# A transformer layer with a shared expert and 64 routed experts: the shared expert is taken out of the batch loop

### What is the reference?

```python
def attention(x):                      # x: 8 batches x 512 tokens x 256, 16 heads of 16
    q, k = relu(x @ Wq) / 4, relu(x @ Wk) / 4
    v, u = x @ Wv, silu(x @ Wu)
    kv = einsum('bhlk,bhlv->bhkv', k, v)
    out = einsum('bhlk,bhkv->bhlv', q, kv)
    return (srms_norm(out) * u) @ Wo

def ffn(xf):                           # xf: all 4096 tokens
    scores = softmax(xf @ gate_w.T)
    gate_vals, idx = top_k(scores, 6)  # 6 of 64 experts for each token
    # place of each (token, expert) in the expert's queue; 128 places each, the rest is dropped
    pos = (cumsum(onehot(idx)) - 1)[idx]
    xe = xf[queue]                     # 64 x 128 x 256
    ye = (silu(xe @ w1) * (xe @ w3)) @ w2          # 176 hidden, routed experts
    routed = sum over the 6 of ye * gate_vals
    z = (silu(xf @ sw1.T) * (xf @ sw3.T)) @ sw2.T  # 352 hidden, shared expert, every token
    return routed + z

x = x + layernorm(attention(layernorm(x)))
x = x + layernorm(ffn(layernorm(x)))
```

### Which lines change?

The shared expert leaves the loop. The loop now has four stages without a register: batch i's projections, i-1's attention output, i-2's output norm, logits and choice, i-3's places in the queues. Each batch's normed rows are loaded back from DRAM (`rows_back`) and transposed again for the shared expert. Batches 0 to 2 and the up products of batch 3 stand between the last batches' output products, logits and table products; the down products of batch 3 and all of batches 4 to 7 are cut into steps, 15 experts to a batch, that stand within the experts' steps. The results of batches 0 to 3 go into the first sum as before; those of 4 to 7 stay in SBUF, and the end adds them. The one-hot operands of the queue table are made anew: 24 chosen (token, expert) pairs per partition in place of 64 experts split into 16 high and 8 low places. Three of the experts' PSUM tiles (`xeT`, `hidT`, `ye`) have one bank in place of two.

```diff
@@ SyncE @@
+            def rows_back(b):
+                if b > 0:
+                    sp.wait_ge(S["pe_hx"], 2 * b)
+                sp.wait_ge(S["dma_rows"], 16 * (b + 1))
+                sp.dma_start(xl, token_rows_of(rows, b, D)).then_inc(S["dma_xl"], 16)
...
@@ VectorE, the loop @@
+            def body(i):
+                A, C, R = i - 1, i - 2, i - 3
...
+                if valid(A):
+                    output_lo(A)
+                if valid(R):
+                    onehots(R)
+                if valid(C):
+                    highest(C)
+                if valid(R):
+                    add_table(R)
+                if valid(C):
+                    choose(C)
+                if valid(i + 1):
+                    rows_lo(i + 1)
+
+            for i in range(B):
+                body(i)
...
@@ VectorE, the end @@
-                    nc.vector.tensor_tensor(total[:, room], s0[:, room], s1[:, room], ALU.add).then_inc(S["dve_total"], 1)
+                    add = nc.vector.tensor_tensor(total[:, room], s0[:, room], s1[:, room], ALU.add)
+                    b, h = n * CT // T, n * CT % T
+                    if b >= SOON:
+                        add.then_inc(S["dve_const"], 1)
+                        dve.wait_ge(S["dve_const"], 2 + n - SOON * T // CT)
+                        dve.wait_ge(S["act_z"], 2 * b + 2)
+                        add = nc.vector.tensor_tensor(total[:, room], total[:, room], z_late[:, b - SOON, h:h + CT], ALU.add)
+                    add.then_inc(S["dve_total"], 1)
...
@@ TensorE, the loop @@
+            def body(i):
+                A, C, R = i - 1, i - 2, i - 3
+                if valid(A):
+                    heads(A)
+                if valid(R):
+                    positions(R)
+                if valid(i):
+                    queries(i)
                     for t in range(T):
...
+                        keys_values(i, t)
+                    gates(i, 0)
+                    gates(i, 1)
+                    blocks_kv(i)
+                if valid(A):
+                    output_T(A)
+                if valid(C):
+                    gate_rows_T(C)
+                    logits(C)
+                if i == 0:
+                    rows_T(1)
+                if valid(A):
+                    output_product(A)
+                if valid(i + 1) and i > 0:
+                    rows_T(i + 1)
+                if valid(R):
+                    queue_table(R)
+
+            for i in range(B):
+                body(i)
+
+            heads(B - 1)
+            positions(B - 3)
+            h_rows_T(0)
+            h_up_both(0, 0)
+            output_T(B - 1)
...
+            h_rows_T(3)
+            for j in range(3):
+                h_up_both(3, j)
...
@@ TensorE, the shared expert @@
+            def h_rows_T(b):
+                pe.wait_ge(S["dma_xl"], 16 * (b + 1))
+                for c_ in range(K):
+                    h_free(b, c_)
+                    transposes(xl, c_, h_bank(b, c_), "pe_hx")
+
+            def h_up(b, j, part, k):
+                o, w = CHUNKS[j]
+                if k == 0:
+                    h_free(b, 2 + 2 * j + part)
+                if j == 0 and part == 0:
+                    pe.wait_ge(S["act_xh"], 2 * b + k + 1)
+                    pe.wait_ge(S["dve_xl"], 2 * b + k + 1)
+                cols = slice(part * FS + o, part * FS + o + w)
+                last = product(bank[h_bank(b, 2 + 2 * j + part)][0:w, :], [(parts(s13_hi, s13_lo, ALL, k, cols), parts(x2T_hi, x2T_lo, ALL, k, ALL))],
+                               start=(k == 0), stop=(k == K - 1))
+                if k == K - 1:
+                    last.then_inc(S["pe_up"], 1)
...
@@ TensorE, the experts' steps @@
                     tokens_T(e + 1)
                 if e < E:
                     expert_up(e)
-                if e == 0:
-
-                    down(B - 1)
-                if e == 1:
-                    pe.wait_ge(S["act_z"], 2 * B)
+                for b in range(SOON - 1, B):
+                    at_ = late_step(e, b)
+                    for t in range(T):
+                        if at_ == ((13, 13, 14, 14) if b < SOON else (14, 14, 15, 15))[t]:
+                            h_down(b, t)
+                    if b >= SOON and at_ == 0:
+                        h_rows_T(b)
+                    if b >= SOON and 1 <= at_ <= 12:
+                        h_up(b, (at_ - 1) // 4, (at_ - 1) // 2 % 2, (at_ - 1) % 2)
                 if 1 <= e <= E:
                     hidden_T(e - 1)
                 if e >= 2:
```

More of the change, by code:

```diff
@@ L38 @@
 CHUNKS = [(0, 128), (128, 128), (256, 96)]
[L39 to L41 removed]
+CHOICE = 4096
+J = T * TOPK
 ACC_ROWS = 1 + N + P
[L43 removed]
 WB = 8
@@ L194, in wait_apart, with half, valid, y_bank @@
         def wait_apart(engine, *waits):
-            waits = [(S[n], v if isinstance(v, int) else engine.compute_val(v)) for n, v in waits]
             engine.wait_ge(S["pool_const"], 1)
-            for semaphore, value in waits:
-                engine.wait_ge(semaphore, value)
+            for n, v in waits:
+                engine.wait_ge(S[n], v)
         def tile_of(t):
             return slice(t * P, (t + 1) * P)
-        def at(buffer, b):
-            return buffer[:, b] if isinstance(b, int) else buffer[:, bass.ds(b, 1)].squeeze(1)
+        def half(ap, c_):
+            return ap[:, 2 * c_:2 * c_ + 2, :].rearrange("p t d -> p (t d)")
         def token_rows_of(tensor, b, width):
             first = 1 + b * L
[L212 to L244, removed]
+            return tensor[first:first + L, 0:width].rearrange("(t p) d -> p t d", p=P)
+        def valid(b):
+            return 0 <= b < B
+        ITERATIONS = B + 3
+        def y_bank(b):
+            return 0 if b == B - 1 else 6
+        def rows_bank(b):
+            return 2 if b >= B - 2 else 4
+        def table_bank(b):
+            return 3 if b >= B - 3 else 5
+        H_BANKS = 5
+        def h_bank(b, n):
+            return H_BANKS + (10 * b + n) % 3
         def expert_steps(engine, step, after=2):
@@ L282, in shared_rows_out @@
                 sp.dma_start(token_rows_of(sums[0], b, D), z_sb).then_inc(S["dma_z"], 16)
[L284 to L308, removed]
+            for b in range(B - 2):
+                rows_out(b)
+            rows_back(0)
+            sp.wait_ge(S["pe_kv"], B)
+            sp.wait_ge(S["pe_trx"], 2 * B)
+            load_expert(0)
+            load_expert(1)
+            rows_back(1)
+            sp.wait_ge(S["pool_un"], B)
+            sp.wait_ge(S["pe_out"], 2 * B)
+            load_expert(2)
+            load_expert(3)
+            sp.wait_ge(S["pe_tro"], 2 * B)
+            for e in range(4, 7):
+                load_expert(e)
+            rows_out(B - 2)
+            shared_rows_out(0)
+            rows_back(2)
+            sp.wait_ge(S["pool_x1"], 2 * B)
+            load_expert(7)
+            rows_out(B - 1)
+            shared_rows_out(1)
+            rows_back(3)
+            shared_rows_out(2)
+            rows_back(4)
+            shared_rows_out(3)
             for e in range(WB, E):
@@ L443, in _ @@
-            steps(pool, body)
+            for i in range(ITERATIONS):
+                if valid(i - 2):
+                    output_factors(i - 2)
+                    residual(i - 2)
+                if valid(i - 1):
+                    gates(i - 1)
+                if valid(i - 2):
+                    residual_factors(i - 2)
+                if valid(i + 1):
+                    row_factors(i + 1)
+                if i >= B:
+                    for j in range(3):
+                        hidden_lo(i - B, j)
@@ new lines, in gates, with output_hi @@
+            def gates(b):
+                if b > 0:
+                    act.wait_ge(S["pool_un"], b)
+                for c_ in range(2):
+                    act.wait_ge(S["pe_u"], 2 * b + c_ + 1)
+                    nc.scalar.activation(half(u_sb, c_), bank[c_][:, :], ACT.Silu).then_inc(S["act_u"], 1)
+            def output_hi(b):
+                if b > 0:
+                    act.wait_ge(S["pe_wo"], 2 * b)
+                for c_ in range(K):
+                    act.wait_ge(S["pe_tro"], 2 * b + c_ + 1)
+                    hi_part(oT_hi[:, c_, :], bank[c_][:, :], "act_oT")
@@ new lines, in _ @@
+            output_rows(B - 1, 0)
+            output_rows(B - 1, 1)
+            for c_ in range(2):
+                h_out(0, c_)
+            h_rows_hi(1)
+            h_silu(1, 0)
+            rows_for_experts(B - 1)
+            h_hidden_hi(1, 0)
+            gate_rows(B - 1)
+            h_silu(1, 1)
+            h_hidden_hi(1, 1)
+            exponential(B - 1)
+            h_silu(1, 2)
+            h_hidden_hi(1, 2)
+            for c_ in range(2):
+                h_out(1, c_)
+            h_rows_hi(2)
@@ L705, in xeT_copy @@
+            for j in range(3):
+                h_silu(2, j)
+                h_hidden_hi(2, j)
+            for c_ in range(2):
+                h_out(2, c_)
+            h_rows_hi(3)
```

(215 more changed lines are left out.)

1227 lines of the change are left out of this document (482 added, 745 removed).

### What does the profiler show before the change?

The page is one execution under the profiler, slowest core; times in us unless marked ns, Lnnn a source line. Parts: engine busy times, 40 slices in busy tenths (PEclk is TensorE's granted clock), DMA queues, the critical chain, the costliest instruction groups (busy, mean ns, idle before and its releaser), DMA issues. The chain is left out here.

```text
span 623.7 us, 9784 instructions
## 1 busy us (share of the span) xinstructions
PE 483.5 (78%) x2976; PEld 390.8 (63%) x2976; DVE 322.2 (52%) x963; ACT 307.3 (49%) x674; POOL 312.2 (50%) x295
## 2 busy tenths in 40 slices
PE   2998999999999999994778498987788878892000
PEld 1787788898988889893666375655556556661000
DVE  5254788897888988769698110111011011010895
ACT  5555658647566674643642143444343444441343
POOL 4122333342432334224340548778777778784586
PEclk9999999999999999996979598999998899897555
DMA  9910010101001010006104469999999999977794
GB/s 298 372 45 1 1 44 34 44 35 42 0 34 42 34 42 34 15 29 177 44 2 142 122 182 253 275 255 263 266 245 236 250 271 260 252 161 143 233 314 162
DMA packets 60857, 88.13 MB, mean 141 GB/s; under 512 B 5426, under 2 KB 44308, under 8 KB 60820
## 3 DMA queue, kind: packets, MB, share of 16 engines
q1 hardware_dynamic: 48532, 68.79, 34.5%
q0 software_dynamic: 12288, 18.88, 15.2%
HBM read 61.18 MB, written 26.48 MB: 141 GB/s over the span
## 5 line engine op out<-in xcount | busy, mean ns | idle before, releaser
L1084 DVE TENSOR_TENSOR work<-work,bank 128x176 f32<-128x176 f32 x64 | 21.6, 338 | 192.1 <-ACT work L715 192.1
L462 POOL DMA_INDIRECT sums<-work,scatter_rows x64 | 101.5, 1586 | 34.7 <-issue 12.6
L369 POOL TENSOR_TENSOR small<-small,neg_half 128x4 f32<-128x4 f32 (+1 forms) x40 | 42.3, 1057 | 105.2 <-DVE small L788 89.8
L1422 PE MATMUL bank<-work 128*128 128x352 f32 x256 | 92.6, 487 | 0.0
L454 POOL DMA_INDIRECT work<-token_rows,gather_rows x64 | 63.2, 987 | 28.2 <-issue 27.3
L389 POOL TENSOR_TENSOR hT_lo<-work,hT_hi 128x512 fp32r<-128x512 f32 (+1 forms) x24 | 31.7, 1326 | 80.2 <-ACT hT_hi L505 80.2
L1440 PE MATMUL bank<-work 88*128 88x256 f32 x256 | 67.2, 386 | 0.0
L1412 PE MATMUL bank<-ident,work 128*128 128x128 f32 x128 | 27.9, 301 | 38.9 <-DMA work<-token_rows,gather_rows 38.8
L1422 PEld LDWEIGHTS bank<-work 128*128 128x128 f32 x256 | 46.3, 201 | 15.0 <-issue 2.5
L1412 PEld LDWEIGHTS bank<-ident,work 128*128 128x128 f32 x128 | 15.7, 147 | 55.3 <-DMA work<-token_rows,gather_rows 44.8
L1136 PE MATMUL bank<-ident,work 128*128 128x128 f32 x192 | 27.6, 295 | 25.5 <-ACT work L519 17.0
(11 more groups left out here) (153 smaller groups left out, 1257.5 us busy)
## 6 DMA issues: line engine op xcount, KB each, us to landing
work<-w SPq DMA_DIRECT2D x64, 352.0 KB, 4.9
work<-w SPq DMA_DIRECT2D x64, 192.0 KB, 5.1
work<-sums SPq DMA_DIRECT2D x32, 256.0 KB, 4.1
token_rows<-work SPq DMA_DIRECT2D x8, 640.0 KB, 3.2
sums<-work SPq DMA_DIRECT2D x1, 4224.0 KB, 17.4
resid<-x SPq DMA_DIRECT2D x8, 512.0 KB, 8.8
sums<-work SPq DMA_DIRECT2D x8, 512.0 KB, 2.9
result<-work SPq DMA_DIRECT2D x16, 256.0 KB, 2.9
```

What stands on the lines that cost most here:

```text
L369: pool.tensor_tensor(out_, in_, neg_half[:, 0:in_.shape[1]], ALU.pow).then_inc(S[done], 1)
L462: pool.indirect_dma_start(out=sums[e % NS], out_offset=bass.IndirectOffsetOnAxis(ap=scatter_rows[:, e:e + 1], axis=0), in_=ye[:, e % YS, : ...
L1422: last = nc.tensor.matmul(bank[2 + e % 2][:, 0:2 * F], xeT[:, e % 2, c_, :], w13_sb[slot][:, c_, :], start=(c_ == 0), stop=(c_ == K - 1))
```

### How fast was the old version?

| | |
|---|---|
| median of the timed runs | 622.92 us |
| the profiled execution: its own time, its span | 625.61 us, 623.7 us |
| TensorE (PE) busy over the span | 483.5 us (78%) |
| VectorE (DVE), ScalarE (ACT), GpSimd (POOL) busy | 322.2, 307.3, 312.2 us |
| 345 to 580 us (experts): PE busy, granted clock, DMA share | 181.08 of 235 us, 0.91, 0.88 |
| 580 to 624 us (end): PE, DVE busy | 0 and 36.88 of 44 us |
| start of the first expert's gather, first scatter, last scatter | 349.25, 367.38, 568.63 us |
| start of the attention's output products of batch 0, and of batch 7 | 32.4 us, near 276.5 us |

### What did the forecast say?

TensorE was taken to bound the loop and, at 3.4 us against GpSimd's 3.18, the experts. Loop end near 229 us, experts from 297, last scatter at 527, then 55 us plus eight additions of 0.7: 588 us, between 570 and 606.

### Did it help?

Run time went up by 7.0%.

The changed kernel takes 670.13 us (median of 5 runs, 663.34 to 670.55) against 623.38 us: 1.0699 times the kernel before (95% interval 1.0645 to 1.0753). The prediction was 588 us.

The account below looks back on a forecast made before the run.

Parts of the forecast that it names:

- In the loop TensorE sets the pace: Old loop: TensorE, busy 36.81 of 38 us, bounds it, so six full iterations each lose the shared expert's 12.6 us.
- 29 us in place of 37.65 for an iteration, some 48 us in all: New loop: an iteration takes 29 us, not 37.65, so the loop ends some 48 us earlier, near 229 us.
- The wait that was named: New loop: next batch's queries wait for rows_lo, made after the choice of experts, eating part of the 12.6 us gain.
- The experts start on TensorE at 297 us: Between loop and experts: shared batches 50 us, last batches 12, stalls about 6; experts start at 297 us, not 352.
- The term for the last batches: Behind the loop: heads, output, logits and tables of the last batches add 12 us.
- An expert takes 3.5 us; 224 in place of 204 us: Experts' steps: four shared batches add 0.9 us per expert; 3.4 us, with stalls 3.5; 64 experts about 224 us, not 204.
- Eight additions of 0.7 us: End: 55 us as before, plus eight additions of 0.7 us each.
- The way to a slower kernel: Single banks: shared steps stall experts to 4.3 us each, loop stays at 33 us, near 660 us; slower had chance 0.05.

### Why was the prediction wrong?

**Main cause.** The shared expert was taken from the place where it was cheapest. With it left out altogether the two kernels take 0.943 and 0.947 of the time before, so the new loop, its tables and the experts' single banks by themselves change the time by 0.3%, which is less than the intervals. The shared expert costs 35 us at its old places and 77 us at its new ones, and the difference of 42 us is nearly all of the measured 7%. By the profiled executions, with it less without it, the changed kernel pays 41.8 us between the last batch's heads (its attention output products) and the first expert (116.2 less 74.4), 23.5 us in the experts' steps (236.7 less 213.2), 7.2 us at the end (62.1 less 54.9) and nothing in the loop; the old kernel paid 20.4 us in the loop, 7.0 between, 6.4 in the experts' steps and nothing at the end.

**Where the miss lies.** The predicted 588 us were 229 us to the last heads, 68 from there to the first expert, 230 to the last scatter and 61 to the end. Measured were 246.5, 116.2, 236.7 and 62.1 us. Of the 73.5 us between 588 and the profiled span of 661.5, 17.5 lie in the loop, 48.2 between loop and experts, 6.7 in the experts' steps and 1.1 at the end. The steps that failed are, in order of time, that TensorE paces the old loop, and, with the most weight, that behind the loop only TensorE's own work counts.

**"In the loop TensorE sets the pace."** This is the step that failed first. It was read from a busy time of 36.81 of 38 us at full clock. With most of the shared expert's products cut, so that TensorE lost about 11 us in each iteration, an iteration of the old kernel went from 37.65 to 36.3 us; one of them ran at full clock with TensorE busy 27.2 of 36.0 us, so the clock is not what kept it long. With all of the shared expert gone iterations took 33.9 to 35.3 us, and the last heads started 20.4 us earlier. So taking the shared expert out of the old loop is worth 20.4 us there, not 48. What held it was VectorE's and ScalarE's work and the waits between the engines, as far as the traces tell: VectorE was busy 32 of 36 us with the products cut, and with no shared expert TensorE's longest waits were for VectorE's choice of experts (up to 3.5 us) and for rows normed by ScalarE (up to 2.6 us). Neither was shortened by itself, so which of them holds it is open. The Trainium skill says this of the measure itself: "Perfetto Trace Analysis", section "Identifying the Most-Contended Engine", calls TensorE's matmul busy share a poor measure of how near it is to its limit. This case's trace bears that out: 97% busy, and 11 us of work worth 1.4 us.

**"29 us in place of 37.65 for an iteration, some 48 us in all."** In the profiled run the last heads start 29.8 us earlier, at some 34 us per iteration; kernels with the same loop gained 23 to 25 us, at 35.4 us per iteration. The wait that was named, of the next batch's queries for the low parts that VectorE makes behind the choice of experts, does not show: TensorE stands for the choice itself (1.72 us), and the low parts, begun at 185.84 us, are there when the queries start at 187.49. What was left out is the clock: it was 1.00 in the old loop and is 0.81 to 0.89 in the new one, and a product of 512 columns takes 0.63 us after that wait, 0.39 us six microseconds later. With products that nobody reads put into two of TensorE's holes the clock rose to 0.90 to 0.95, the kernel took 658.2 in place of 670.1 us, and an iteration 33.4 us. So at least 12 us of the kernel were due to the low clock. The last heads then started 36.7 us earlier than in the kernel before; the other 11 us of the predicted 48 were not separated. The Trainium skill's "TensorE: Matmul & The Clock Gate", section "HAM oscillation — how this bites in real kernels", tells of a kernel whose clock falls in every round because TensorE waits between its bursts. The traces here agree in kind: once the shared expert no longer stands in the holes, the granted clock is 0.81 to 0.89 in the new loop, and 0.85 to 0.95 in the old loop's iterations of 33.9 to 35.3 us.

**"The experts start on TensorE at 297 us."** This is the largest miss: they start at 362.7. The step added up TensorE's work from the last heads on, 50 us for the shared batches, 12 for the last batches and 6 for stalls, as if that work filled the holes of the chain, the row of dependent steps through all engines that the last batches have to go through; 116.2 us were measured in place of 68. The term for the last batches was the one most too small: with everything of the shared expert put behind them, their chain took 69.6 us to the first gather, though TensorE was busy for only 28.7 of it, and with the shared expert left out the first expert started after 74.4 us. TensorE's two longest waits in that chain were 11.3 us for VectorE and 11.1 us for ScalarE. The granted clock in it was 0.59; what it would take at full clock was not tested.

The four batches by themselves took 68.3 us in place of 50: TensorE was busy for 55.3 of it and waited for 13.0, of which 7.3 were for high and low parts that other engines split off. The two pieces share only 22 us when interleaved: 137.9 us one after the other, 116.2 us mixed, so the mixing in the engines' order is not what makes this part long. Of the 41.8 us that the shared expert adds here, 18.2 go when most of its products are cut and 23.6 stay (98.0 less 74.4). Those 23.6 are not waits alone: TensorE is then still busy for 48.0 us, against 26.9 without the shared expert, at a granted clock of 0.62. How they divide among the products and transposes left, the low clock and the round trips was not tested.

**"An expert takes 3.5 us; 224 in place of 204 us."** The number came out: 3.53 us from the first scatter to the last, 222.5 us in all. The even spread behind it, 0.9 us of TensorE more for every expert, did not, and here luck had a part: 45 of the 63 distances between scatters are still at most 3.25 us, near GpSimd's own 3.18, and 19 us of the excess lie in nine of them, at the three seams from one shared batch to the next. At the seam whose scatters are 5.29, 4.17 and 5.69 us apart TensorE is the one that is late: it is busy for 12.83 of 15.1 us, with the products of two down steps, and waits 2.27 us for the new batch's low parts. With most of the shared expert's products cut this part takes 226.5 us, in place of 236.7 with them and 213.2 without any shared expert, so ten of the 23.5 us are those products. Of the 13.3 that stay, 8.8 are four waits of TensorE at the batches' starts for their copied rows; the rest was not separated. The working was also short by some 5 us: from 297 us, with the 14.9 us that lay between the first expert's transposes and the first scatter before and 63 steps of 3.5 us, the last scatter comes at 532 us, not at 527.

**"Eight additions of 0.7 us."** Nearly right: 55.1 became 62.1 us, and the added instruction takes 1.25 us, not 0.7, which makes a step of the end 3.3 us in place of 2.4.

**The way to a slower kernel** had been named as 660 us, from a loop at 33 us and experts at 4.3 us, stalled behind the single banks of PSUM, the memory that TensorE writes its products to. The time came out near by luck. The loop did stay at 34 us, but the experts took 3.53 us, and the largest loss came between the two, where this way had none. TensorE's waits in the experts' steps for ScalarE, which empties those banks, are 2.5 us in all.

### What carries over to other kernels?

Before work is moved out of a loop, ask what the loop takes without it: cut most of the products, leave the rest, and time that; then look at an iteration that ran at full clock, since fewer products can also lower the clock (from 1.00 to 0.91 here). A TensorE that is busy 97% of a stage can still be waiting for others, and then the work to be moved is nearly free where it is. A drain in which TensorE is idle for over a quarter of the time, as here (48.34 of 67 us busy), may be a chain: batches put into it are hidden only in part (22 of 68 us here).

### What did the runs show of the hardware that was not expected?

Work that nobody reads made the kernel faster: with 23 more products of 256 columns per iteration the granted clock of the loop was 0.90 to 0.95 in place of 0.81 to 0.89, and the kernel took 12 us less. In the end stage an addition of 128x512 fp32 whose output tile is also one of its inputs took 1.25 us where the addition just before it, of the same size, took 0.68; timeline of VectorE in the changed kernel:

```profile
626.75 0.68 DVE L1109 TENSOR_TENSOR work<-work 128x512 f32<-128x512 f32 x1
627.47 1.25 DVE L1115 TENSOR_TENSOR work<-work,late 128x512 f32<-128x512 f32 x1
...
630.04 0.68 DVE L1109 TENSOR_TENSOR work<-work 128x512 f32<-128x512 f32 x1
630.76 1.24 DVE L1115 TENSOR_TENSOR work<-work,late 128x512 f32<-128x512 f32 x1
```

Why the second is slower was not tested. It is also the one that runs beside an addition of GpSimd's (0.72 us, from 627.45), which may be the reason as well.
